# Weighted sums in three blocks over two steps of the attention loop

## The chip, the cores and the metric

The kernel runs on one core of a Trainium2 chip. The metric is device time in microseconds (us) of one execution of the whole program. The engines go by their short names: PE is the matrix engine and PEld its weight loads, DVE the vector engine, ACT the scalar engine, POOL the GpSimd engine, SP the engine that only issues DMAs. PSUM is the memory that PE writes into; it has 8 banks, each of 128 partitions by 512 fp32 columns.

## The reference

The input `x` is 2048 tokens of 256 features, the context 1601 tokens of 256 features. Four layers run in sequence. What matters here is that five attentions with 16 heads of 16 features lie in them:

```python
scores = jnp.einsum('bqhd,bkhd->bhqk', q, k) * scale
w = jax.nn.softmax(scores, axis=-1)
out = jnp.einsum('bhqk,bkhd->bqhd', w, v)
```

Two of them (layer 0 and layer 3) are self-attention over 2048 keys; three (layers 0, 1 and 3) look at the 1601 context tokens. In between lie projections, two feed-forward blocks, an evidence attention with one head, and a block of three experts. Everything is fp32 in and out.

## The kernel before

Each attention is one call of `attention_phase`. The queries are cut into four chunks of 512 and the heads into four groups of four; the 16 pairs of a chunk and a group are the **units** (`NU`). The keys are cut into tiles of 128: 16 tiles for 2048 keys, 13 for 1601 (`KT`). One unit and one key tile make a **step** `G`, so that a phase has 256 or 208 steps, and the five phases have 1136.

For a step PE computes four **scores**, one for each head (`score`, L796 to L805): a matmul of 64 rows by 128 columns of weights, with 512 queries as the moving side. Heads of even and odd number stand in the lower and upper 64 rows of the array. ACT takes the exponential of each into `probs` (L879). Then PE forms the **weighted sums** (`weigh`, L807 to L817): for each of the four heads the values and a block of ones, 32 columns wide, are the weights, and the 512 columns of `probs` the moving side; the four heads write the four 32-partition strips of one PSUM bank, `acc`. These operands are fp32, not the fp32r of the scores, and each such matmul is run as two passes, which is why the trace counts 9088 of them for 1136 steps of four. One call of `weigh` is called a **block** below: eight weight loads and eight matmuls.

The softmax needs the largest score of each query ahead of time. PE computes these scores once more in the other orientation in **pieces** (`take_piece`, L770 to L794), 512 keys at a time, and DVE reduces each to its maximum (L906). A unit has 64 pieces in the long phases, 48 and four short ones (L791, L909) in the others, and one "turn" (a transpose, L776, that DVE takes in two instructions, L894 and L897), whose result goes through DRAM (SP, L748 and L753) into extra rows of the queries of that unit. So PE computes pieces some steps ahead of the scores: about four in each step, and none in the last unit of a phase.

Buffers that tie the engines to each other: the scores have three PSUM banks in turn, so that score h waits for the exponential h-3 (L803). In the last unit four more banks are free, and it waits for h-7. The pieces have four banks, so that piece n waits for the reduction of n-4 (L773). `probs` has two buffers of four heads. A block for step G-1 waits for all four exponentials of G-1 (L811), and, if it is the first of a unit, for the copy of the finished sums out of `acc` (L813, copy in L866). PE runs its instructions in the order in which they were issued.

The order on PE in step G is written out in L849 to L858: score, two pieces, score, score, the remaining pieces, score, and then the block of step G-1:

```python
for j, pieces in ((odd, 2), (1 - odd, 0), (2 + odd, end), (3 - odd, 0)):
    score(U, s, j, h).then_inc(s_st.sem, 1)
    ...
if G:
    weigh(G - 1)
```

`odd` is chosen so that a score and the piece beside it lie in different halves of the array's rows.

Of the kernel before, what the change touches and what calls it, by code (L numbers as in the profile page):

```python
# [17 lines left out]
DH = D // NH  # L18
# [3 lines left out]
CH = 512  # L22
# [5 lines left out]
HG = 4  # L28
# [14 lines left out]
NU = NG * NCH  # L43
# [7 lines left out]
def tile_rows(n, i):  # L51
    return min(P, n - i * P)
# [643 lines left out]
def attention_phase(nc, m, nk, masked, values, operands):  # L696
# [5 lines left out]
    s_st, s_p, s_av, s_acc, s_mx, s_mt, s_nm, s_m1, s_ones, s_mo, s_mi, s_init = (  # L702
        m.sig[n] for n in ("scores_ready", "probs_ready", "av_done", "acc_saved", "max_ready", "max_taken",
                           "maxes_ready", "m_part1", "ones_set", "m_out", "m_in", "constants"))
    s_pr, s_tk, s_vb = (m.sig[n] for n in ("proj_ready", "proj_taken", "v_biased"))
    KT = -(-nk // P)
# [8 lines left out]
    with ExitStack() as ctx:  # L715
# [4 lines left out]
        vst = sb("vst", [P, NT, NH, 2 * DH])  # L720
        probs = sb("probs", [P, 2, HG, CH])
# [4 lines left out]
        acc = ctx.enter_context(nc.psum_tensor(f"at{m.uid}_acc", [P, CH], F32))  # L726
# [3 lines left out]
        def score_bank(h):  # L730

            if h < LAST:
                return scores[:, h % 3, :]
            return mxp[:, (h - LAST) % 7, :] if (h - LAST) % 7 < 4 else scores[:, (h - LAST) % 7 - 4, :]

        def score_user_before(h):

            if h < LAST:
                return h - 3
            return h - 7 if h - LAST >= 7 else LAST - 1 if h - LAST >= 4 else -1  # L740
        block = ctx.enter_context(nc.Block())

        @block.sync
        def _(sp):
            def spread_max(U):

                sp.wait_ge(s_mt.sem, s_mt.at(turns[U] + 1))
                sp.dma_start(m.m_scratch[U % 2].rearrange("a i q -> i a q"), mparts[:, U % 2, :, :].bitcast(F32)  # L748
                             ).then_inc(s_mo.sem, 16)
                sp.wait_ge(s_mo.sem, s_mo.at(16 * (U + 1)))  # L750
                for e in range(HALVES):
                    low = HALF_ROWS * e + MAX_ROW
                    sp.dma_start(qst[low:low + PARTS, U % QRING, :, :].bitcast(F32),  # L753
                                 m.m_scratch[U % 2, :, e * HP * QT:(e + 1) * HP * QT, :].rearrange(
                                     "a (h i) q -> a h (i q)", h=HP)).then_inc(s_mi.sem, 16)

            load_keys(m, sp, kst, 1, nk, s_k[1])
            for u in range(1, QRING):
                load_queries(m, sp, qst, u, s_q[u % QRING])
            for U in range(NU):  # L760
                spread_max(U)
                if 1 <= U and U + 2 < NU:
                    sp.wait_ge(s_st.sem, s_st.at(U * HG * KT))
                    load_queries(m, sp, qst, U + 2, s_q[(U + 2) % QRING])
            sp.wait_ge(s_mi.sem, s_mi.at(32 * NU))


        @block.tensor
        def _(pe):
            def take_piece(n):  # L770

                what, u, *at = stream[n]
                pe.wait_ge(s_mt.sem, s_mt.at(n - 3))  # L773
                if what == "turn":
                    pe.wait_ge(s_nm.sem, s_nm.at(u + 1))
                    last = pe.transpose(mxp[0:items, n % 4, 0:P], mmax[:, u % 2, :, :].rearrange("p e n -> p (e n)"),  # L776
                                        m.ident[:, :])
                else:
                    i, qt, part, e = at
                    c, g = divmod(u, NG)  # L780
                    rows = slice(HALF_ROWS * e, HALF_ROWS * e + MAX_ROW)
                    if n == starts[u]:
                        pe.wait_ge(s_q[u % QRING].sem, s_q[u % QRING].at(16 * LOADS * (u // QRING + 1)))
                        pe.wait_ge(s_k[g // 2].sem, s_k[g // 2].at(16 * LOADS))
                    if what == "part":
                        key, width = whole[part]
                        last = pe.matmul(mxp[:, n % 4, 0:width], qst[rows, u % QRING, i, qt * P:(qt + 1) * P],  # L787
                                         kst[rows, g, i, key:key + width], start=True, stop=True)
                    else:
                        for t in range(QT):  # L790
                            last = pe.matmul(mxp[:, n % 4, t * rest:(t + 1) * rest],  # L791
                                             qst[rows, u % QRING, i, t * P:(t + 1) * P],
                                             kst[rows, g, i, rest_key:nk], start=True, stop=True)
                last.then_inc(s_mx.sem, 1)  # L794

            def score(U, s, j, h):  # L796
                G = U * KT + s
                r = tile_rows(nk, s)
                rows = slice(HALF_ROWS * (j % HALVES), HALF_ROWS * (j % HALVES) + KROWS)
                if h >= LAST and h - LAST < 4:  # L800
                    pe.wait_ge(s_mt.sem, s_mt.at(len(stream)))
                else:
                    pe.wait_ge(s_p.sem, s_p.at(score_user_before(h) + 1))  # L803
                return pe.matmul(score_bank(h)[0:r, :], kst[rows, U % NG, j // 2, s * P:s * P + r],  # L804
                                 qst[rows, U % QRING, j // 2, :], start=True, stop=True)  # L805

            def weigh(G):  # L807
                U, s = divmod(G, KT)
                g = U % NG
                r = tile_rows(nk, s)  # L810
                pe.wait_ge(s_p.sem, s_p.at(HG * (G + 1)))  # L811
                if s == 0:
                    pe.wait_ge(s_acc.sem, s_acc.at(U))  # L813
                for j in range(HG):
                    last = pe.matmul(acc[32 * j:32 * j + 2 * DH, :], vst[0:r, s, g * HG + j, :],  # L815
                                     probs[0:r, G % 2, j, :], start=(s == 0), stop=(s == KT - 1))
                last.then_inc(s_av.sem, 1)  # L817

            def project_v(t):
                pe.wait_ge(s_tk.sem, s_tk.at(t - 2))  # L820
                r = tile_rows(nk, t)
                for k in range(KD):
                    last = pe.matmul(scores[0:r, t % 3, 0:D], v_src[:, k, t * P:t * P + r], vw[:, k, :],  # L823
                                     start=(k == 0), stop=(k == KD - 1))
                last.then_inc(s_pr.sem, 1)

            if masked:
                pe.wait_ge(s_init.sem, s_init.at(NCONST))
            t = 0
            for n in range(FIRST):  # L830
                take_piece(n)
                if n % 3 == 2 and t < KT:
                    project_v(t)
                    t += 1
            assert t == KT
            pe.wait_ge(s_tk.sem, s_tk.at(KT))
            if vb is not None:
                pe.wait_ge(s_vb.sem, s_vb.at(KT))
            pe.wait_ge(s_ones.sem, s_ones.at(1))
            n, h = FIRST, 0  # L840
            for G in range(NU * KT):
                U, s = divmod(G, KT)
                end = min(FIRST + (G + 1) * PER_UNIT // KT, len(stream))
                if s == 0:
                    pe.wait_ge(s_mi.sem, s_mi.at(32 * (U + 1)))
                odd = 1
                if n < end and stream[n][0] != "turn":
                    odd = 1 - stream[n][-1]
                for j, pieces in ((odd, 2), (1 - odd, 0), (2 + odd, end), (3 - odd, 0)):  # L849
                    score(U, s, j, h).then_inc(s_st.sem, 1)  # L850
                    order.append(j)
                    h += 1
                    for _ in range(min(pieces, end - n)):
                        take_piece(n)
                        n += 1
                if G:
                    weigh(G - 1)
            weigh(NU * KT - 1)  # L858


        @block.scalar
# [1125 lines left out]
```

## Time and profile before

| | us |
|---|---|
| median of 3 runs | 4584.85 |
| lowest, highest | 4582.34, 4608.55 |
| the profiled execution, its own time | 4574.38 |
| its span | 4572.6 |
| PE busy | 4243.4 (93%) |
| DVE busy | 3462.5 (76%) |
| ACT busy | 2823.8 (62%) |

The span is that of one profiled execution; 1.8 us of its own time lie outside it. A matmul's busy time includes its way through the array, and matmuls overlap, so that a PE that is busy all the time need not be a PE that could do no more. The granted clock was 0.959 of full speed in the mean.

### The profile page before, as it was taken

Reading aid. Unit: us, or ns where it says so; the run is one execution under the profiler, and the core shown is the slowest. Engines: PE = TensorE matmul, PEld = TensorE weight load, DVE = VectorE, ACT = ScalarE, POOL = GpSimd, SP = SyncE. Lnnn points to the kernel's source line nnn. Section 1 sums busy time; section 2 is a strip of 40 time slices with the busy share of each in tenths; the row PEclk is TensorE's granted clock in tenths of the full one; section 3 lists DMA queues with packets and bytes.
Section 4 is the critical chain, followed back from the end, with each engine's and each line's share of the span. In section 5 each row is a group of like instructions: output and inputs, shape, how many; then the busy total and the mean of one; then the engine's idle time right before and its main releaser. Section 6 shows DMA issues by size and latency. Waiting matters only on the chain. (4 is left out here: it accounts for less than half of the span.)

```text
span 4572.6 us, 64606 instructions
## 1 busy us (share of the span) xinstructions
PE 4243.4 (93%) x24280; PEld 2095.5 (46%) x24280; DVE 3462.5 (76%) x6184; ACT 2823.8 (62%) x5380; POOL 245.6 (5%) x192
## 2 busy tenths in 40 slices
PE   5899999889999898999988999889999987999988
PEld 3433333444444484444446678733333334444447
DVE  5899999489999547999943224579999947999954
ACT  2477777537777643777752324337777762777764
POOL 2000000100000121000010000110000012000012
PEclk8899999989999998999998989989999987999999
DMA  5200000030000003000000010040000004000001
GB/s 190 71 10 12 10 11 9 29 120 13 15 12 12 23 16 116 15 12 12 12 12 29 1 40 1 30 120 12 9 12 12 9 19 131 12 12 15 13 5 39
DMA packets 79333, 143.35 MB, mean 31 GB/s; under 512 B 15629, under 2 KB 33614, under 8 KB 76715
## 3 DMA queue, kind: packets, MB, share of 16 engines
q1 hardware_dynamic: 71144, 119.66, 8.4%
q10 hardware_dynamic: 7878, 19.57, 1.5%
q8 instruction: 192, 3.15, 0.3%
q14 instruction: 119, 0.97, 0.1%
HBM read 94.90 MB, written 44.27 MB: 30 GB/s over the span
## 5 line engine op out<-in xcount | busy, mean ns | idle before, releaser
L906 DVE TENSOR_REDUCE at_mpart<-at_mxp 128x1 f32<-128x512 f32 x4352 | 2706.9, 683 | 220.4 <-PE at_mxp L787 207.5
L879 ACT ACTIVATE at_probs<-at_scores 128x512 f32<-128x512 f32 (+1 forms) x4377 | 2277.8, 607 | 618.2 <-PE at_scores L804 616.7
L804 PE MATMUL at_scores<-qst,kst 64*128 64x512 f32 (+1 forms) x4377 | 1598.0, 450 | 45.9 <-ACT at_probs L879 9.5
L787 PE MATMUL at_mxp<-kst,qst 62*128 62x512 f32 x4352 | 1368.9, 437 | 66.3 <-PEq L472 59.1
L804 PEld LDWEIGHTS at_scores<-qst,kst 64*128 64x128 f32 (+1 forms) x4377 | 719.1, 184 | 1382.4 <-ACT at_probs L879 1277.1
L815 PE MATMUL at_acc<-at_probs,at_vst 128*32 128x512 f32 (+1 forms) x9088 | 1217.9, 608 | 21.8 <-ACT at_probs L879 17.7
L787 PEld LDWEIGHTS at_mxp<-kst,qst 62*128 62x128 f32 x4352 | 723.0, 190 | 223.5 <-DVE at_mpart L906 79.7
L815 PEld LDWEIGHTS at_acc<-at_probs,at_vst 128*32 128x32 f32 (+1 forms) x9088 | 179.3, 108 | 327.8 <-ACT at_probs L879 221.6
L1048 DVE RECIPROCAL op_rd<-op_po 128x16 f32<-128x16 f32 x80 | 18.7, 234 | 210.8 <-PE op_po L1001 210.8
L1742 DVE TENSOR_TENSOR ex_hid_low<-ctxT,ex_hid_high 128x512 fp32r<-128x512 f32 x56 | 38.7, 691 | 138.9 <-ACT ex_hid_high L1677 138.9
L386 POOL TENSOR_SCALAR nm_xn<-x_sb,x_mean_var,nm_rstd 128x256 f32<-128x256 f32 x32 | 41.9, 1319 | 1863.6 <-DVE nm_rstd L367 1863.6
L522 PE MATMUL pj_ps<-attn,w 128*128 128x512 f32 x256 | 123.2, 625 | 15.1 <-DVE attn L558 12.4
L1673 ACT ACTIVATE ctxT<-ex_pu,mod 128x512 f32<-128x512 f32 x56 | 38.5, 688 | 139.4 <-PE ex_pu L1636 120.7
L1212 DVE TENSOR_TENSOR ff_hid_low<-ff_hid,ff_hid_high 128x512 fp32r<-128x512 f32 x64 | 46.6, 728 | 102.8 <-ACT ff_hid_high L1199 102.7
L871 ACT COPY at_vst<-at_scores 128x256 f32<-128x256 f32 (+1 forms) x71 | 26.5, 373 | 140.8 <-PE at_scores L823 140.8
L1192 ACT ACTIVATE ff_hid<-ff_pu,mod 128x512 f32<-128x512 f32 x64 | 44.2, 690 | 103.2 <-PE ff_pu L1151 103.2
L909 DVE TENSOR_REDUCE at_mpart<-at_mxp 128x4 f32<-128x264 f32 x192 | 77.9, 427 | 25.1 <-PE at_mxp L791 25.1
L791 PEld LDWEIGHTS at_mxp<-kst,qst 62*128 62x128 f32 x768 | 92.1, 191 | 9.4 <-DVE at_mpart L906 2.4
L879 ACT ACTIVATE at_probs<-at_mxp 128x512 f32<-128x512 f32 (+1 forms) x167 | 93.4, 756 | 4.4 <-PE at_mxp L804 4.3
L1039 ACT COPY op_aT<-op_pt 128x256 f32<-128x256 f32 x80 | 29.8, 373 | 103.2 <-PE op_pt L1009 103.2
L1334 PE MATMUL ev_po<-ev_probsT,v_sb 128*128 128x512 f32 (+1 forms) x208 | 92.4, 597 | 0.7 <-ACT ev_probsT L1385 0.7
L791 PE MATMUL at_mxp<-kst,qst 62*128 62x66 f32 x768 | 92.3, 265 | 0.0
(232 smaller groups left out, 3735.6 us busy)
## 6 DMA issues: line engine op xcount, KB each, us to landing
q_parts<-pj_parts SPq DMA_DIRECT2D x40, 512.0 KB, 3.9
qst<-q_parts SPq DMA_DIRECT2D x300, 64.0 KB
k_parts<-pj_parts SPq DMA_DIRECT2D x34, 512.0 KB, 3.7
qst<-q_parts SPq DMA_DIRECT2D x300, 32.0 KB
kst<-k_parts ACTq DMA_DIRECT2D x12, 400.2 KB
kst<-k_parts SPq DMA_DIRECT2D x12, 400.2 KB
kst<-k_parts ACTq DMA_DIRECT2D x8, 512.0 KB
kst<-k_parts SPq DMA_DIRECT2D x8, 512.0 KB
```

The costliest lines, as they stand in the source:

```text
L386: nc.gpsimd.tensor_scalar(xn[:, t, :], m.x[:, t, :], m.x_mean_var[:, t, 0:1], rstd[:, t:t + 1], ALU.subtract, ALU.mult).then_inc(s_np.sem, 1)
L522: last = pe.matmul(ps[:, i % 4, 0:n], w[k], x[k], start=(k == 0), stop=(k == KD - 1))
L787: last = pe.matmul(mxp[:, n % 4, 0:width], qst[rows, u % QRING, i, qt * P:(qt + 1) * P], kst[rows, g, i, key:key + width], start=True, sto ...
L791: last = pe.matmul(mxp[:, n % 4, t * rest:(t + 1) * rest], qst[rows, u % QRING, i, t * P:(t + 1) * P], kst[rows, g, i, rest_key:nk], start ...
L804: return pe.matmul(score_bank(h)[0:r, :], kst[rows, U % NG, j // 2, s * P:s * P + r], qst[rows, U % QRING, j // 2, :], start=True, stop=True)
L815: last = pe.matmul(acc[32 * j:32 * j + 2 * DH, :], vst[0:r, s, g * HG + j, :], probs[0:r, G % 2, j, :], start=(s == 0), stop=(s == KT - 1))
L879: nc.scalar.activation(probs[0:r, G % 2, order[h], :], score_bank(h)[0:r, :], ACT.Exp, scale=1.0 / DH ** 0.5).then_inc(s_p.sem, 1)
L906: nc.vector.reduce_max(mpart[:, u % 2, e, i * QT + qt, part:part + 1], mxp[:, n % 4, 0:whole[part][1]], AX).then_inc(s_mt.sem, 1)
L909: nc.vector.reduce_max(mpart[:, u % 2, e, i * QT:(i + 1) * QT, part], mxp[:, n % 4, 0:QT * rest].rearrange("p (t n) -> p t n", n=rest), AX ...
L1192: nc.scalar.activation(hid[:, i % RG, :], pu[:, i % RU, :], ACT.Gelu, bias=cols(m.mod, b1_col + f)).then_inc(s_g.sem, 1)
L1212: nc.vector.tensor_tensor(hr[1][:, i % RG, :], hid[:, i % RG, :], hr[0][:, i % RG, :].bitcast(F32), ALU.subtract).then_inc(s_hl.sem, 1)
L1334: last = pe.matmul(po[:, k, :], m.v[0:r, kt, k * P:(k + 1) * P], probsT[0:r, c % 2, kt, :], start=(kt == 0), stop=(kt == NC2 - 1))
```

## The change

`weigh` gets a range of query columns, and works on those alone. Its waits are made in the call that starts at column 0, and the signal that the sums of the step are done (`s_av`) is given in the call that ends at column 512. The flag that starts an accumulation is set in the first half alone.

In a step of odd number the whole block of step G-1 is issued behind the third score and its piece. In a step of even number it is issued in two halves of 256 columns: one behind the second score and its piece, and one at the end of the step, behind the fourth. The pieces now go one behind each score; where a step has five, two go behind the first. In the last step of a phase an extra whole block stands at the end, as before.

```diff
-            def weigh(G):
+            def weigh(G, q0, q1):
+
                 U, s = divmod(G, KT)
                 g = U % NG
                 r = tile_rows(nk, s)
-                pe.wait_ge(s_p.sem, s_p.at(HG * (G + 1)))
-                if s == 0:
-                    pe.wait_ge(s_acc.sem, s_acc.at(U))
+                queries = slice(q0, q1)
+                if q0 == 0:
+                    pe.wait_ge(s_p.sem, s_p.at(HG * (G + 1)))
+                    if s == 0:
+                        pe.wait_ge(s_acc.sem, s_acc.at(U))
                 for j in range(HG):
-                    last = pe.matmul(acc[32 * j:32 * j + 2 * DH, :], vst[0:r, s, g * HG + j, :],
-                                     probs[0:r, G % 2, j, :], start=(s == 0), stop=(s == KT - 1))
-                last.then_inc(s_av.sem, 1)
+                    last = pe.matmul(acc[32 * j:32 * j + 2 * DH, queries], vst[0:r, s, g * HG + j, :],
+                                     probs[0:r, G % 2, j, queries], start=(s == 0 and q0 == 0),
+                                     stop=(s == KT - 1 and q1 == CH))
+                if q1 == CH:
+                    last.then_inc(s_av.sem, 1)
...
-                for j, pieces in ((odd, 2), (1 - odd, 0), (2 + odd, end), (3 - odd, 0)):
+                first = max(end - n - 3, 1)
+                for j, pieces in ((odd, first), (1 - odd, 1), (2 + odd, 1), (3 - odd, 1)):
                     score(U, s, j, h).then_inc(s_st.sem, 1)
                     order.append(j)
                     h += 1
                     for _ in range(min(pieces, end - n)):
                         take_piece(n)
                         n += 1
-                if G:
-                    weigh(G - 1)
-            weigh(NU * KT - 1)
+                    if G % 2 and j == 2 + odd:
+                        weigh(G - 1, 0, CH)
+                    if G and G % 2 == 0 and j == 1 - odd:
+                        weigh(G - 1, 0, CH // 2)
+                if G and G % 2 == 0:
+                    weigh(G - 1, CH // 2, CH)
+            weigh(NU * KT - 1, 0, CH)
```

## Rows read from the trace of the kernel before

**Rows 1.** The page, busy time of each engine over the whole span.

```profile
PE 4243.4 (93%) x24280; PEld 2095.5 (46%) x24280; DVE 3462.5 (76%) x6184; ACT 2823.8 (62%) x5380; POOL 245.6 (5%) x192
```

**Rows 2.** Who waited for whom: total us, times, longest.

```profile
PEld at_scores L804 <- ACT at_probs L879: 1277.1, 1897, 1.7
...
ACT at_probs L879 <- PE at_scores L804: 616.7, 987, 2.1
...
DVE at_mpart L906 <- PE at_mxp L787: 207.5, 810, 6.0
```

**Rows 3.** Timeline of two steps: start us, us, instructions merged, idle before them.

```profile
588.61 0.18 PEld L804 LDWEIGHTS at_scores<-qst,kst 64*128 64x128 f32 x1 [0.84 <-ACT at_probs L879]
588.61 0.50 PE L804 MATMUL at_scores<-qst,kst 64*128 64x512 f32 x1
...
588.95 0.40 PE L804 MATMUL at_scores<-qst,kst 64*128 64x512 f32 x1
...
589.18 2.48 DVE L906 TENSOR_REDUCE at_mpart<-at_mxp 128x1 f32<-128x512 f32 x4 [0.18 <-PE at_mxp L787]
...
589.21 2.07 ACT L879 ACTIVATE at_probs<-at_scores 128x512 f32<-128x512 f32 x4 [0.60 <-PE at_scores L804]
589.86 0.18 PEld L804 LDWEIGHTS at_scores<-qst,kst 64*128 64x128 f32 x1 [0.48 <-ACT at_probs L879]
...
590.28 0.16 PEld L815 LDWEIGHTS at_acc<-at_probs,at_vst 128*32 128x32 f32 x8 [0.24 <-issue]
590.28 1.06 PE L815 MATMUL at_acc<-at_probs,at_vst 128*32 128x512 f32 x8
591.28 0.18 PEld L804 LDWEIGHTS at_scores<-qst,kst 64*128 64x128 f32 x1 [0.84 <-ACT at_probs L879]
...
591.87 1.08 ACT L879 ACTIVATE at_probs<-at_scores 128x512 f32<-128x512 f32 x2 [0.60 <-PE at_scores L804]
```

**Rows 4.** Groups of instructions by line and shape: count, busy, mean ns.

```profile
L815 PE MATMUL at_acc<-at_probs,at_vst 128*32 128x512 f32 x8704 | 1166.7, 608 | 19.9 <-ACT at_probs L879 15.8 <-ACT attn L866 4.1
...
L1334 PE MATMUL ev_po<-ev_probsT,v_sb 128*128 128x512 f32 x192 | 85.7, 597 | 0.7 <-ACT ev_probsT L1385 0.7
L1018 PE MATMUL op_py<-op_w,op_aT 128*128 128x256 f32 x320 | 82.9, 385 | 8.5 <-POOL op_bb L987 5.5 <-DMA op_bb<-in_L_xcond_ca_proj_b 1.2 <-DMA op_bb<-in_L_xcond_bp 1.0
L909 DVE TENSOR_REDUCE at_mpart<-at_mxp 128x4 f32<-128x264 f32 x192 | 77.9, 427 | 25.1 <-PE at_mxp L791 25.1
```

**Rows 5.** Timeline of the last unit of the first phase.

```profile
835.63 0.16 PEld L815 LDWEIGHTS at_acc<-at_probs,at_vst 128*32 128x32 f32 x8 [0.67 <-ACT at_probs L879]
...
837.60 0.16 PEld L815 LDWEIGHTS at_acc<-at_probs,at_vst 128*32 128x32 f32 x8 [0.67 <-ACT at_probs L879]
...
839.56 0.64 PE L815 MATMUL at_acc<-at_probs,at_vst 128*32 128x512 f32 x4 [0.23 <-ACT at_probs L879]
```

**Rows 6.** The copy out of `acc`, one a unit: first and last start, four windows.

```profile
L866 ACT COPY attn<-at_acc x15: 587/588/617, 228.4 to 831.0; 128x512 f32<-128x512 f32 x15
...
L866 ACT COPY attn<-at_acc x15: 586/588/617, 1039.9 to 1530.0; 128x512 f32<-128x512 f32 x15
...
L866 ACT COPY attn<-at_acc x2: 586/602/617, 831.0 to 862.2; 128x512 f32<-128x512 f32 x2
...
L866 ACT COPY attn<-at_acc x2: 587/602/617, 1530.0 to 1555.0; 128x512 f32<-128x512 f32 x2
```

**Rows 7.** Timeline, DVE around the end of a unit's maxima and the turn.

```profile
602.52 0.69 DVE L906 TENSOR_REDUCE at_mpart<-at_mxp 128x1 f32<-128x512 f32 x1 [0.18 <-PE at_mxp L787]
...
603.38 1.88 DVE L906 TENSOR_REDUCE at_mpart<-at_mxp 128x1 f32<-128x512 f32 x3
...
605.87 4.46 DVE L906 TENSOR_REDUCE at_mpart<-at_mxp 128x1 f32<-128x512 f32 x7
```

**Rows 8.** Timeline, the maxima's way back to the queries, and the next unit's first score.

```profile
607.41 0.53 SPq L753 DMA_DIRECT2D qst<-m_scratch  x2
...
612.92 0.50 PE L804 MATMUL at_scores<-qst,kst 64*128 64x512 f32 x1
```

## The prediction

> **What bounds the kernel now.** The page comes first: PE is busy for 93% of the span, DVE for 76%, ACT for 62% [rows 1]. That is an average over attention and the rest, and a busy PE is not a full one, so it names no bound. The list of waits shows that in attention two engines wait for each other: the scores' weight loads sit 1277.1 us behind exponentials, and ACT 616.7 us behind scores; DVE waits only 207.5 us for pieces [rows 2].
>
> The timeline of a step tells why [rows 3]. The first score's weights load at 588.61; ACT starts its exponential at 589.21, 0.60 later. The fourth score needs the bank of the first, so its load waits until 589.86, 0.65 behind the start of that exponential. The block of weighted sums follows 0.42 behind (590.28), and the next step's first score can load its weights 1.00 behind that (591.28). 0.60 + 0.65 + 0.42 + 1.00 = 2.67, and the next exponential starts at 591.87, 2.66 behind the last: this **loop** over PE and ACT is the whole period. ACT's four exponentials would need 4 x 0.49 = 1.98 (0.49 is (2.07 - 1.08) / 2). DVE has 0.18 to spare: one reduction follows the other in 0.60 ((2.48 - 0.69) / 3, [rows 3, 7]), four take 2.39. The block is the longest link, and nothing of ACT's runs beside its end, because only three scores can be banked ahead.
>
> In units: 14 intervals between copies give 43.04 (16 steps) and 35.01 (13 steps) [rows 6], so 2.69 a step with the extras of a unit. The last unit of a phase, with seven banks and no pieces, is another matter: 31.2 and 25.0 [rows 6], 1.97 from block to block [rows 5], which is ACT at its pace.
>
> **The change, part by part.** It touches 15 of 16 units in one way (15 x 71 = 1065 steps of the five phases) and the last ones in another (71 steps).
>
> *A half block.* The row of 128x512 fp32 matmuls has a mean of 597 ns, that of 128x256 has 385 [rows 4]: 0.212 for 256 columns. A block has two passes, so a half block takes 1.00 - 2 x 0.212 = 0.58 from its load to the next score's. Two halves cost 0.16 more than a whole, and a score whose load had been hidden behind a neighbour now isn't (its matmul shows 0.50 instead of 0.40, [rows 3]). 563 steps are split (127 in each long phase, 103 in each short one): 4504 more matmuls, as many loads. That is PE time that nothing hides if PE is the bound; here it counts only through the loop. By the Trainium skill, TensorE: Matmul & The Clock Gate, section "Wait — 56ns, not 53.3ns?", a matmul can cost about 62 ns of issue when decoded in microcode; eight would need an estimated 0.50 and not 0.42, and the gain below would be some 70 us smaller. The trace speaks against it: four matmuls of a block show 0.64 in all where one has a mean of 0.608, eight loads 0.16 [rows 4, 5], about 0.01 apart.
>
> *The new loop, over two steps.* Zero is the moment when the fourth exponential of an odd step releases PE. The first half block starts. At 0.58 the third score of the even step loads; its exponential starts at 1.18, the fourth at 1.67 (0.49 later; its score came 0.34 behind the third's, as 588.95 behind 588.61). That exponential releases PE at 1.67 + 0.65 = 2.32. PE meanwhile: fourth pair at 0.92, second half block 0.32 later (0.42 less the 0.10 of a hidden load) at 1.24, the odd step's first score at 1.82, its second at 2.16; a third could load at about 2.29, so it is the exponential, at 2.32, that decides. The third score loads at 2.32, the whole block at 2.74, the fourth score at 3.74, its exponential starts at 4.34 and releases PE at 4.99. The loop is **4.99 for two steps** against 5.33: 0.17 less a step, 1065 x 0.17 = **181 us less**.
>
> *Does DVE keep up?* Eight reductions take 4.78 of 4.99. Over a unit it has 64 x 0.60 and 0.26 for the end of the maxima and 0.69 for the turn (603.38 - 602.52 - 0.60 and 605.87 - 603.38 - 3 x 0.60, [rows 7]), 39.4 against a unit of 43.04 - 16 x 0.17 = 40.3; in the short phases 48 x 0.60 + 4 x 0.35 (427 ns [rows 4] less an overlap of 0.08, an estimate) + 0.95 = 31.2 against 32.8. So yes, with 1 us a unit to spare. This is the far end of the gain too: with DVE full, 30 x 3.7 + 45 x 3.9 = 285 us less.
>
> *Pieces one behind each score.* As many as before, beside the same halves of the rows; four banks are about as much buffer as before. Nothing, as long as DVE has the spare time above; without it, the second rival.
>
> *The wait of a unit's first block for the copy.* The copy takes 0.59 [rows 6] on ACT. Before, the block that needs it came a whole step later and did not feel it. Now, where that step is even (every second unit of a short phase), two scores are ahead and two behind it: at most 0.59 for some 23 units, 14 us; where it is odd, the third score and 0.42 lie in between, so about 0.1. On the other side the extra 0.4 that a unit shows beyond 16 x 2.66 may shrink. I take nothing, and keep 14 us for the range.
>
> *The last units.* Here scores run ahead, and the block waits for the fourth exponential only. Before, no score of that step stood behind the block. Now the fourth score (odd) or the third and fourth (even) do, and a loop appears: odd 1.00 + 0.60 + 0.65 = 2.25; even 0.58 + 0.60 + 0.49 + 0.65 = 2.32. Mean 2.29 against 1.97: 71 x 0.32 = **23 us more**.
>
> *SP's queue.* Its DMAs stay where they are. The maxima go back at 607.41 to 607.94, the unit's first score comes at 612.92 [rows 8]; a period shorter by 6% leaves this slack.
>
> **Sum.** -181 + 23 = -158. The profiled execution took 4574.38, so 4416; the median is 10.5 above it, so **4427 us**.
>
> **Bounds.** The half block is what no row shows. From below, half of a whole one, 0.50: the first half shortens the loop by 0.08, 43 us more gain, 4384. From above, as long as a whole one: the first rival. Between these far ends I take 0.58, the value nearest to the 256-column row. If a half costs 0.08 more, 0.66, the loop is 4.99 + 2 x 0.08 - 0.03 = 5.12 (the excess counts twice, once the spare 0.03 of the second half is gone), and 69 us of the gain are lost, with the last units and the copy some 85: 4512.
>
> **Rivals.**
>
> *Slower: a half block costs as much as a whole.* If a block is paced by its sixteen instructions and not by its columns, a half takes 1.00. The loop becomes 4.99 + 2 x 0.42 - 0.03 = 5.80, 0.235 more a step than now, 250 us; the last units 71 x 0.53 = 37. That is 4872. It decides from 0.16 more for each half on (0.74), where gain and loss are even. For it: 1.00 for 16 instructions is 62 ns each, the very figure of the Trainium skill's page on TensorE, same section, if loads were decoded so as well. Against it: the eight loads in 0.16 and the four matmuls 0.01 apart [rows 3, 5], and the 0.212 between the shapes [rows 4]. 0.08, with lesser forms of it.
>
> *No gain: DVE starves at every block.* Each block now shows DVE an idle gap of 0.18 [rows 3], and there are three in two steps: 4.78 + 0.54 = 5.32, the present pace. With the last units 4608. For it: DVE's waits today follow just those blocks. Against it: the gap before a whole block's pieces is 0.42 + 1.00, behind a half it is only 0.32 + 0.58, and pieces are spread out evenly, so that DVE has two or three ahead. 0.11.
>
> *More than forecast: the loop isn't the limit, DVE is.* -285 + 23: 4323. For it: all that stands between is latency between engines. Against it: today's loop closes to 0.01. 0.08.
>
> *The change doesn't do what it says:* the order on PE is the order written, so no more than 0.01.
>
> **Chances.** Forecast with its bounds (4384 to 4512) 0.66; more gain 0.08; a smaller gain (4512 to 4539) 0.06; DVE starving 0.11; slower 0.08 and the remnant 0.01. About 1%, 46 us, is what a measurement can tell from no change. Below 4539: 0.66 + 0.08 + 0.06 = 0.80. Within 1%: most of the starving case, 0.11. Slower: 0.09. The range of 8 in 10 is **4375 to 4535**: it takes in the bounds and part of the cases beside them.
>
> **What would show it.** The `at_acc` matmuls are 13592 instead of 9088, the 256-column ones at about 0.40 each, and a half block's load stands 0.58 ahead of the next score's. Copies come 40.3 and 32.8 apart, and 36.6 and 29.7 in the last units. ACT's exponentials in an even step break into two and two, behind the half block. DVE's idle time in attention falls below today's 207.5. It is wrong if a half block takes over 0.66, if DVE shows idle time behind each of three blocks, or if ACT waits for something other than the third score of an even step and the fourth of an odd.

## The result

| | before | after |
|---|---|---|
| median, us | 4584.46 (4 runs) | 4421.06 (4 runs) |
| lowest to highest | 4582.34 to 4608.55 | 4415.55 to 4433.55 |
| ratio, 95% interval | | 0.9637 (0.9604 to 0.9670) |

The forecast was 4427, 158 us less; measured are 163 us less. The profiled execution after the change is the slowest of the four, 4433.55 with a span of 4431.8.

### The profile page after: what moved, and what is told of

It reads as the page before. It is cut to its first block and busy times, and to the rows that moved or that the text cites. A ratio compares the mean times of both kernels' runs of the same rounds, so it can differ in the third digit from the quotient of the medians.

```text
span 4431.8 us, 73614 instructions
## 1 busy us (share of the span) xinstructions
PE 4046.0 (91%) x28784; PEld 2007.7 (45%) x28784; DVE 3421.4 (77%) x6184; ACT 2880.5 (65%) x5380; POOL 245.1 (6%) x192
## 5 line engine op out<-in xcount | busy, mean ns | idle before, releaser
L916 DVE TENSOR_REDUCE at_mpart<-at_mxp 128x1 f32<-128x512 f32 x4352 | 2668.7, 681 | 122.0 <-PE at_mxp L787 116.1
L889 ACT ACTIVATE at_probs<-at_scores 128x512 f32<-128x512 f32 (+1 forms) x4377 | 2329.7, 598 | 395.9 <-PE at_scores L804 384.6
L787 PE MATMUL at_mxp<-kst,qst 62*128 62x512 f32 x4352 | 1510.1, 451 | 63.6 <-PEq L472 59.4
L804 PE MATMUL at_scores<-qst,kst 64*128 64x512 f32 (+1 forms) x4377 | 1491.2, 439 | 4.3 <-ACT at_probs L889 4.3
L818 PE MATMUL at_acc<-at_probs,at_vst 128*32 128x256 f32 (+3 forms) x13592 | 1337.1, 465 | 124.4 <-ACT at_probs L889 101.6
L804 PEld LDWEIGHTS at_scores<-qst,kst 64*128 64x128 f32 (+1 forms) x4377 | 688.9, 184 | 1001.9 <-ACT at_probs L889 897.6
L787 PEld LDWEIGHTS at_mxp<-kst,qst 62*128 62x128 f32 x4352 | 693.2, 190 | 150.7 <-issue 70.9
L818 PEld LDWEIGHTS at_acc<-at_probs,at_vst 128*32 128x32 f32 (+1 forms) x13592 | 270.0, 108 | 709.8 <-ACT at_probs L889 380.5
L881 ACT COPY at_vst<-at_scores 128x256 f32<-128x256 f32 (+1 forms) x71 | 26.5, 373 | 169.1 <-PE at_scores L828 169.1
L791 PEld LDWEIGHTS at_mxp<-kst,qst 62*128 62x128 f32 x768 | 95.1, 194 | 11.0 <-DVE at_mpart L916 3.4
L1409 ACT ACTIVATE ev_probs<-ev_ps,ev_nb 128x1601 f32<-128x1601 f32 x16 | 25.6, 1597 | 104.3 <-DVE ev_nb L1379 104.3
```

The lines of the kernel that those rows point to most:

```text
L791: last = pe.matmul(mxp[:, n % 4, t * rest:(t + 1) * rest], qst[rows, u % QRING, i, t * P:(t + 1) * P], kst[rows, g, i, rest_key:nk], start ...
L818: last = pe.matmul(acc[32 * j:32 * j + 2 * DH, queries], vst[0:r, s, g * HG + j, :], probs[0:r, G % 2, j, queries], start=(s == 0 and q0 = ...
L889: nc.scalar.activation(probs[0:r, G % 2, order[h], :], score_bank(h)[0:r, :], ACT.Exp, scale=1.0 / DH ** 0.5).then_inc(s_p.sem, 1)
L916: nc.vector.reduce_max(mpart[:, u % 2, e, i * QT + qt, part:part + 1], mxp[:, n % 4, 0:whole[part][1]], AX).then_inc(s_mt.sem, 1)
```

## The profile after

First the page's busy times, the counterpart of [rows 1]:

```profile
PE 4046.0 (91%) x28784; PEld 2007.7 (45%) x28784; DVE 3421.4 (77%) x6184; ACT 2880.5 (65%) x5380; POOL 245.1 (6%) x192
```

PE has 4504 instructions more, as counted, and yet is busy for 197 us less. A busy time counts every stretch in which some matmul is under way, so it is no measure of work; why it fell isn't shown, and nothing below rests on it. The list of waits, against [rows 2]:

```profile
PEld at_scores L804 <- ACT at_probs L889: 897.6, 1621, 1.7
...
ACT at_probs L889 <- PE at_scores L804: 385.5, 1479, 1.9
...
DVE at_mpart L916 <- PE at_mxp L787: 116.1, 182, 6.0
```

All three fell: 1277 to 898, 617 to 386, 208 to 116. DVE didn't starve. Now two steps of the timeline, against [rows 3] (start us, us, instructions merged, idle before):

```profile
591.75 0.64 PE L818 MATMUL at_acc<-at_probs,at_vst 128*32 128x256 f32 x8 [0.21 <-ACT at_probs L889]
...
592.32 0.18 PEld L804 LDWEIGHTS at_scores<-qst,kst 64*128 64x128 f32 x1 [0.41 <-ACT at_probs L889]
...
592.86 1.09 ACT L889 ACTIVATE at_probs<-at_scores 128x512 f32<-128x512 f32 x2 [0.18 <-PE at_scores L804]
592.99 0.16 PEld L818 LDWEIGHTS at_acc<-at_probs,at_vst 128*32 128x32 f32 x8 [0.37 <-issue]
...
593.56 0.18 PEld L804 LDWEIGHTS at_scores<-qst,kst 64*128 64x128 f32 x1 [0.41 <-ACT at_probs L889]
...
593.90 0.63 PE L804 MATMUL at_scores<-qst,kst 64*128 64x512 f32 x2
594.00 0.18 PEld L787 LDWEIGHTS at_mxp<-kst,qst 62*128 62x128 f32 x1
594.14 0.40 PE L787 MATMUL at_mxp<-kst,qst 62*128 62x512 f32 x1
594.15 1.57 ACT L889 ACTIVATE at_probs<-at_scores 128x512 f32<-128x512 f32 x3 [0.21 <-PE at_scores L804]
594.47 0.16 PEld L818 LDWEIGHTS at_acc<-at_probs,at_vst 128*32 128x32 f32 x8 [0.29 <-issue]
...
595.46 0.18 PEld L804 LDWEIGHTS at_scores<-qst,kst 64*128 64x128 f32 x1 [0.84 <-ACT at_probs L889]
...
596.00 1.57 ACT L889 ACTIVATE at_probs<-at_scores 128x512 f32<-128x512 f32 x3 [0.27 <-PE at_scores L804]
...
596.64 0.16 PEld L818 LDWEIGHTS at_acc<-at_probs,at_vst 128*32 128x32 f32 x8 [0.65 <-ACT at_probs L889]
596.64 0.64 PE L818 MATMUL at_acc<-at_probs,at_vst 128*32 128x256 f32 x8 [0.21 <-ACT at_probs L889]
597.21 0.18 PEld L804 LDWEIGHTS at_scores<-qst,kst 64*128 64x128 f32 x1 [0.41 <-ACT at_probs L889]
...
597.75 0.60 ACT L889 ACTIVATE at_probs<-at_scores 128x512 f32<-128x512 f32 x1 [0.18 <-PE at_scores L804]
```

At 594.47 the whole block of the odd step starts, 0.99 later the fourth score loads, its exponential starts at 596.00 and releases the first half block at 596.64, whose third score can load 0.57 later (597.21) and start its exponential at 597.75. The third exponential of the even step before started at 592.86, so two steps take 4.89.

One place in the middle decides more than it seems. The fourth exponential of the even step starts at 593.35 and frees the third score of the odd step 0.65 later, at 594.00, when the weights of the piece beside it load. But PE is still taking in the pair before (593.90), so the matmuls of score and piece start only at 594.14, 0.24 behind that pair, and the whole block 0.33 behind them. From the first half block at 591.75 to the whole block at 594.47, then, PE runs on its own order without waiting for an exponential: 0.57 + 0.67 + 0.57 + 0.91 = 2.72. The way over the exponentials would have led to 2.67 (0.57 + 0.54 + 0.49 + 0.65 + 0.42). The two are nearly level, and PE's own is the longer by 0.05.

The groups, against [rows 4]: the 256-column ones have a mean of 392 ns.

```profile
L818 PE MATMUL at_acc<-at_probs,at_vst 128*32 128x256 f32 x8672 | 694.6, 392 | 118.0 <-ACT at_probs L889 98.2 <-ACT attn L876 19.5
L818 PE MATMUL at_acc<-at_probs,at_vst 128*32 128x512 f32 x4368 | 586.8, 609 | 4.3 <-ACT at_probs L889 1.4 <-ACT attn L876 1.0
```

The copies of the sums, against [rows 6]: 39.91 us a unit ((788.8 - 230.0) / 14) and 32.87 ((1469.7 - 1009.5) / 14), where it was 43.04 and 35.01; the last units take 35.0 and 28.3, where it was 31.2 and 25.0.

```profile
L876 ACT COPY attn<-at_acc x15: 592/592/593, 230.0 to 788.8; 128x512 f32<-128x512 f32 x15
...
L876 ACT COPY attn<-at_acc x15: 579/580/593, 1009.5 to 1469.7; 128x512 f32<-128x512 f32 x15
...
L876 ACT COPY attn<-at_acc x2: 586/589/592, 788.8 to 823.8; 128x512 f32<-128x512 f32 x2
...
L876 ACT COPY attn<-at_acc x2: 579/582/586, 1469.7 to 1498.0; 128x512 f32<-128x512 f32 x2
```

**Why the two spans differ by less than the medians.** From the first exponential to the start of the last copy, the five attentions together took 3023.8 us before and 2851.4 after: 172 less. All the rest, which has the same code in both, took 1548.8 and 1580.4. That goes with the clock, as the stretch between the first and the second attention shows, first of before, then of after (columns: length, busy us of PE, PEld, DVE, ACT, POOL with counts, granted clock, DMA share, GB/s):

```profile
862.30:1002.30 140.00, 113.65 (x433) 69.21 (x433) 109.26 (x234) 34.22 (x69) 22.14 (x7) 0.86 0.39 121
```

```profile
823.80:974.10 150.30, 123.41 (x432) 73.72 (x432) 109.65 (x234) 34.16 (x69) 22.13 (x7) 0.81 0.36 112
```

The same instructions, 10 us apart, with more time at the lower of the two clock levels (1.2 and 2.4 GHz) in the second. In the 14 profiled executions of this study this rest lies between 1539 and 1580 us, with 314 to 399 us of it at 1.2 GHz. Nearly all that varies are five stretches, each from the first reduction of a piece to the first exponential of its attention: 228 us before and 256 after, 28 of the 32 us between the two, with 62 us more of them at 1.2 GHz. What is left is 1321 to 1328 us in all 14. So the attention's own time and the copies are the sharper measure below, and differences of under 10 us in a median say little.

## The experiments

Two theories stood at the beginning. The **loop theory** is that of the prediction: the period is a chain over PE and ACT, and the change shortens it because only half a block stands between the fourth exponential of an odd step and the scores behind it. The **rivals**: the gain comes from feeding DVE more evenly, or merely from the block's place in the middle of a step, or DVE is the limit after the change.

### The changed kernel again

> The changed kernel once more, as a base for the others of this group. All theories: 4415 to 4435 us, copies out of acc 39.87 us apart in the long phases and 33.2 and 32.5 in turn in the short ones.

Measured: 4419.53, ratio 0.9640 (0.9617 to 0.9663), the attentions 2849.7 us. The base holds.

### The pieces alone

```diff
-                if G and G % 2 == 0:
-                    weigh(G - 1, CH // 2, CH)
+                if G:
+                    weigh(G - 1, 0, CH)
```

(and the calls inside the loop taken out; the pieces stay one behind each score)

> The block is whole and at the end of every step, as before the change; only the pieces are placed one behind each score. Loop theory (the link from the first exponential over the fourth score and the block sets the period): nothing changes, copies 43.0 us apart, 4575 to 4595 us. Rival (the even spacing of the pieces feeds DVE better and brings part of the gain): copies under 42 us apart, below 4550 us.

Measured: 4583.38, ratio 0.9999 (0.9986 to 1.0012), copies 43.0 apart:

```profile
L872 ACT COPY attn<-at_acc x15: 585/587/620, 236.6 to 839.2; 128x512 f32<-128x512 f32 x15
```

The even spacing of the pieces by itself is worth nothing. The rival falls.

### The whole block in the middle, no halves

```diff
-                    if G % 2 and j == 2 + odd:
+                    if G and j == 2 + odd:
                         weigh(G - 1, 0, CH)
-                    if G and G % 2 == 0 and j == 1 - odd:
-                        weigh(G - 1, 0, CH // 2)
-                if G and G % 2 == 0:
-                    weigh(G - 1, CH // 2, CH)
```

> The block is whole and stands behind the third score in every step, none is split. Loop theory: from the fourth exponential of a step over the next third score (0.47 us to the block), the block (0.99), the fourth score (0.54) and back (0.65) is 2.65 us, the period of before; in the last units 0.99 + 0.54 + 0.65 = 2.18 instead of 1.97, 15 us in all. Copies 43 apart, 4590 to 4615 us. Rival (it is the place in the middle of the step that brings the gain, the halves are only ballast): copies near or under 40 apart, 4380 to 4430 us.

Measured: 4557.57, ratio 0.9934 (0.9910 to 0.9959), copies 42.1 and 34.3 apart, but for three units that ran partly at 1.2 GHz. Most of the gain is missing, so the place alone doesn't make it. But it is 0.7% faster than before, where no gain was expected. Its timeline:

```profile
601.09 0.18 PEld L804 LDWEIGHTS at_scores<-qst,kst 64*128 64x128 f32 x1 [0.84 <-ACT at_probs L885]
...
601.63 2.06 ACT L885 ACTIVATE at_probs<-at_scores 128x512 f32<-128x512 f32 x4 [0.54 <-PE at_scores L804]
602.27 0.18 PEld L804 LDWEIGHTS at_scores<-qst,kst 64*128 64x128 f32 x1 [0.65 <-ACT at_probs L885]
...
602.71 0.16 PEld L818 LDWEIGHTS at_acc<-at_probs,at_vst 128*32 128x32 f32 x8 [0.24 <-ACT at_probs L885]
603.70 0.18 PEld L804 LDWEIGHTS at_scores<-qst,kst 64*128 64x128 f32 x1 [0.84 <-ACT at_probs L885]
```

0.54 + 0.64 + 0.44 + 0.99 = 2.61: the loop has the same links as before, but the way from the score's load to the exponential is 0.54 and not the 0.60 of [rows 3]. The exponential in this loop is the fourth of a step; before, it was the first. This is taken up below.

### What cutting costs by itself

```diff
                 if G:
-                    weigh(G - 1)
+                    weigh(G - 1, 0, CH // 2)
+                    weigh(G - 1, CH // 2, CH)
```

(the order of before)

> The order of before, but the block at the end of each step is cut into two halves, one right behind the other: it measures what cutting costs by itself. If a half costs 0.57 us as the trace of the changed kernel shows, the period of 2.66 becomes about 2.80, copies 45.3 us apart, some 4740 us. If the second half needs no new switch of the array, only the fill, less: 43.5 to 44.5. Rival (a block is paced by its instructions): 2.00 for two halves, period 3.6, over 5500 us.

Measured: 4593.76 in its one run, copies 43.1 and 35.05 apart (one unit of 41.2 at a lowered clock left out): all estimates were too high.

```profile
600.30 0.59 PEld L818 LDWEIGHTS at_acc<-at_probs,at_vst 128*32 128x32 f32 x16 [0.25 <-ACT at_probs L885]
601.30 0.18 PEld L804 LDWEIGHTS at_scores<-qst,kst 64*128 64x128 f32 x1 [0.41 <-ACT at_probs L885]
```

The 32 instructions of two halves take 1.00 from the first load to the next score's, just as the 16 of a whole. Cutting costs nothing here. Two halves apart take 1.14 and two together 1.00, so what makes a half cost 0.57 and not 0.50 is paid once each time PE goes over from scores to a block and back. The "slower" rival of the prediction, a block paced by its instructions, is refuted: at 62 ns for each of 32, it would be 1.98.

### Halves in every step

```diff
-                    if G % 2 and j == 2 + odd:
-                        weigh(G - 1, 0, CH)
-                    if G and G % 2 == 0 and j == 1 - odd:
+                    if G and j == 1 - odd:
                         weigh(G - 1, 0, CH // 2)
-                if G and G % 2 == 0:
+                if G:
                     weigh(G - 1, CH // 2, CH)
```

> Halves behind the second and the fourth score in every step. Loop theory: 0.65 + 0.57 + 0.54 + 0.49 = 2.25 us a step, so the loop over ACT is no longer the limit; PE needs twice (0.34 + 0.32 + 0.57) = 2.46 and DVE 39.35 us for 16 steps, 31.2 for 13. Copies 39.4 to 39.9 apart in long phases, 32.0 to 32.4 in short ones (the changed kernel: 39.87, 32.85), the last units 36 and 29.5 (35.0, 28.3): 4385 to 4410 us. Rival (more cuts cost more PE time than they give): copies over 40.5, above 4440 us.

Measured: 4473.93, ratio 0.9754 (0.9739 to 0.9768), copies 40.6 and 33.8 apart. Slower than the change by 1.2%: the expectation was wrong and its rival right. The weight loads of PE:

```profile
601.10 0.18 PEld L804 LDWEIGHTS at_scores<-qst,kst 64*128 64x128 f32 x1 [0.41 <-ACT at_probs L887]
...
601.77 0.16 PEld L818 LDWEIGHTS at_acc<-at_probs,at_vst 128*32 128x32 f32 x8 [0.37 <-ACT at_probs L887]
602.34 0.18 PEld L804 LDWEIGHTS at_scores<-qst,kst 64*128 64x128 f32 x1 [0.41 <-ACT at_probs L887]
...
603.01 0.16 PEld L818 LDWEIGHTS at_acc<-at_probs,at_vst 128*32 128x32 f32 x8 [0.37 <-issue]
603.58 0.18 PEld L804 LDWEIGHTS at_scores<-qst,kst 64*128 64x128 f32 x1 [0.41 <-ACT at_probs L887]
```

Every section is 0.67 + 0.57 = 1.24 (601.10, 602.34, 603.58), and in the first attention a score starts 0.39 to 0.86 us behind the end of the exponential that frees its bank (medians of the four scores of a step): it isn't the exponentials that hold PE up. PE is full, at 2.48 a step and 39.7 for 16. I had 2.46, so that was right; what was missed is the 0.9 us a unit on top (1.5 in the short phases). The starts of the fourth exponentials show where it lies in a long unit: the step with the turn takes 2.86, the one with five pieces 2.70, and the one with the unit's first block, which waits for the copy, 2.81, in place of 2.48. No run took them away singly.

### The last units as before

```diff
-                    if G % 2 and j == 2 + odd:
+                    if G % 2 and j == 2 + odd and U < NU - 1:
                         weigh(G - 1, 0, CH)
-                    if G and G % 2 == 0 and j == 1 - odd:
+                    if G and G % 2 == 0 and j == 1 - odd and U < NU - 1:
                         weigh(G - 1, 0, CH // 2)
-                if G and G % 2 == 0:
+                if G and G % 2 == 0 and U < NU - 1:
                     weigh(G - 1, CH // 2, CH)
+                if U == NU - 1:
+                    weigh(G - 1, 0, CH)
```

> The changed kernel, but in the last unit of each phase the block is whole and at the end of each step, as before the change. Loop theory: the last units go back from 35.0 and 28.3 us to 31.2 and 25.1, 17 us less in all, the other units stay as they are: 4400 to 4410 us where the changed kernel has about 4421. Rival (the last units are longer for another reason, the spare banks say): no change.

Measured: 4396.46, ratio 0.9581 (0.9562 to 0.9600). The last units are back at 31.2 and 25.1:

```profile
L878 ACT COPY attn<-at_acc x2: 586/608/630, 785.5 to 816.7; 128x512 f32<-128x512 f32 x2
...
L878 ACT COPY attn<-at_acc x2: 586/602/617, 1456.5 to 1481.6; 128x512 f32<-128x512 f32 x2
```

The attentions take 2828.2 instead of the 2849.7 of `after_again`: 21 less, 17 for the five units and the rest for two of them that met a lowered clock in the profile of `after_again`. The price of the change in the last units is shown, and this version beats both kernels.

The same for the kernel with halves in every step:

> Halves in every step, but whole blocks at the end of the steps in the last unit: both of the others of this group together. Loop theory: 4365 to 4390 us, the fastest so far. Rival: as halves_every.

Measured: 4453.14, ratio 0.9706 (0.9690 to 0.9723), 21 us below the version with halves everywhere, by the same step (31.2 and 25.1 for the last units); not the fastest and 63 us above the expected range, because of the miss above.

### Is DVE the limit now?

```diff
-                    nc.vector.reduce_max(..., mxp[:, n % 4, 0:whole[part][1]],
+                    nc.vector.reduce_max(..., mxp[:, n % 4, 0:whole[part][1] // 2],
```

(DVE leaves out half of the columns of each 512-wide piece, so the kernel's result isn't the attention's; ACT's scale is set from 1 / sqrt(16) to 0.001, to keep the exponentials finite)

> The changed kernel, but DVE's maxima are taken over half of the columns of each piece (the other half is left out, and the exponentials have a scale of 0.001 so that they stay finite). DVE needs about 0.33 us for one instead of 0.60. Loop theory: eight steps' links of 4.90 us for two steps stay, a unit is at least 39.2 us, so copies 39.2 to 39.7 apart where they are 39.87 now, under 20 us less in all. Rival (DVE is the limit of the changed kernel): copies under 38.5 apart, 4380 us or less.

Measured: one run of 4388.85. The attentions take 2847.8 against 2849.7, and the copies are where they were:

```profile
L876 ACT COPY attn<-at_acc x15: 592/592/592, 223.3 to 781.1; 128x512 f32<-128x512 f32 x15
```

(781.1 - 223.3) / 14 = 39.84. A reduction went from 681 to 415 ns, DVE now stands idle three times in two steps (1055 us behind pieces in all), and the units didn't get shorter. In the units DVE isn't the limit.

The total is 31 us lower all the same, and that isn't in the attentions as counted here. Of the 26.5 us between the profiled executions of `after_again` and of this run, 26.4 lie in the stretches ahead of the first exponentials (241.2 to 214.8 us), where DVE reduces the first 71 to 84 pieces of each attention. The one of the fourth attention took 42.7 us here and 49.3 at the least in the 13 other profiles. So DVE does set the pace there, at least in part; this run also had 23 us less of these stretches at 1.2 GHz, and it is one run only.

### Where the cut lies

Both are `last_whole` with another column for the cut:

```diff
-                        weigh(G - 1, 0, CH // 2)
+                        weigh(G - 1, 0, 384)
...
-                    weigh(G - 1, CH // 2, CH)
+                    weigh(G - 1, 384, CH)
```

> Whole blocks in the last units (as last_whole); elsewhere the split block is cut at column 384 instead of 256, so that the part behind the second score has 384 columns and that at the end of the step 128. Loop theory: the first part lies between the fourth exponential and the third score, so two steps take 4.90 + 0.21 = 5.11 us; copies 41.4 to 41.7 apart, the short ones about 34.2; 4396 + 65 to 100. Rival (what counts is PE's time, the sum of both parts): copies 39.87 and 32.85 as at 256.

> As cut384, but cut at column 128: the first part has 128 columns, the second 384. Loop theory: the way over the exponentials gets 0.21 shorter, but the way over PE alone (first part, 0.34, 0.32, second part, 0.34, 0.23) keeps its 2.27 us and decides then; it was level with the other at 256. So no change: copies 39.7 to 39.9 apart, 4390 to 4405 us. Rival (only the first part is on the path that sets the period): 4.69 for two steps, DVE then decides at 39.4 and 31.2, 4320 to 4340 us.

Measured: cut at 384, 4479.50 in two runs, ratio 0.9772 (0.9736 to 0.9807), copies 41.14 and 33.76 apart in the mean. Cut at 128, 4386.88, ratio 0.9570 (0.9547 to 0.9593), copies 39.79 and 32.80 (`last_whole`: 39.89 and 32.87). So the sum of the parts isn't what counts: with the same work on PE, a longer first part costs 1.25 us a unit, and a shorter one gives 0.1, next to nothing.

Two steps take 5.07 with the cut at 384, 4.89 at 256 and 4.88 at 128. Of the expected 0.21 at 384 came 0.18: the 0.05 by which PE's own way is the longer at 256 has to be used up before the exponentials decide, and leaves 0.16. In the cut at 384 the third score of an odd step starts 0.05 (a median) behind the end of the exponential that frees it, where it is 0.20 at 256 and 0.41 at 128. The two ways are nearly level at 256, as forecast, and at 128 PE's is the only one that counts. ACT shows it for the cut at 128:

```profile
594.82 2.63 ACT L891 ACTIVATE at_probs<-at_scores 128x512 f32<-128x512 f32 x5 [0.25 <-PE at_scores L804]
597.87 1.58 ACT L891 ACTIVATE at_probs<-at_scores 128x512 f32<-128x512 f32 x3 [0.43 <-PE at_scores L804]
```

With 128 columns first, five exponentials run through in a row, and ACT's wait has gone to behind the longer second part.

### The 0.06 us of a step's first exponential

```diff
             for G in range(NU * KT):
                 ...
-                act.wait_ge(s_av.sem, s_av.at(G - 1))
                 for h in range(HG * G, HG * G + HG):
                     act.wait_ge(s_st.sem, s_st.at(h + 1))
```

> The kernel before, but without ACT's wait for the weighted sums ahead of a step's first exponential; the wait for that step's first score, which PE computes behind those sums, stands for it. It tests why a step's first exponential starts 0.60 us behind its score's weight load, and others 0.54. If it is the second wait: the loop of 2.66 us becomes 2.60, copies 42.1 and 34.3 apart, 65 us less, about 4520 us. Rival (the 0.06 belongs to a score that stands first behind a block): no change, 4575 to 4595.

> last_whole without the same wait. In the two-step loop the exponentials that count are the third of an even step and the fourth of an odd one, which have no second wait: copies 39.87 and 32.85 as with it, 4390 to 4405 us. Rival (ACT's extra wait costs wherever it stands): as many steps times 0.06 less, 4330 to 4350 us.

Measured: the kernel before, 4526.08, ratio 0.9873 (0.9848 to 0.9898), copies 42.2 and 34.3 apart; `last_whole`, 4383.27, ratio 0.9560 (0.9538 to 0.9582), copies 39.88 and 32.86, the attentions 2828.2 us with and without. From the timeline of the first:

```profile
595.06 0.18 PEld L804 LDWEIGHTS at_scores<-qst,kst 64*128 64x128 f32 x1 [0.84 <-ACT at_probs L878]
...
595.60 2.07 ACT L878 ACTIVATE at_probs<-at_scores 128x512 f32<-128x512 f32 x4 [0.54 <-PE at_scores L804]
```

0.54 for a first exponential, once it has one wait. That it stands first behind a block isn't the cause. The trace tells what is: with two waits, the one for the score stands ahead of the ACTIVATE as an instruction of its own, and the exponential starts 0.082 us behind the score's signal (the median over 169 steps), with one wait 0.022. The other wait was over long before, at 591.39 for the exponential of 591.87 in [rows 3]. So the second wait cost 0.06 where the loop ran over it: units are 0.84 and 0.70 us shorter, 0.05 for each of the 1065 steps, 57 us in all. (The attentions fell by 62, from 3023.8 to 2961.2, because one unit of the kernel before ran 6 us longer at a lowered clock.) It was 65 that were expected, and 55 by the medians. In the changed kernel the second wait stands beside the loop and costs nothing there. The 13 us between the medians of `last_whole` with and without the wait come from different groups of runs and are in the rest, not in the attentions (1571 and 1554 in the profiles).

## Why the prediction was right

**The bound.** The loop 0.60 + 0.65 + 0.42 + 1.00 was the period. Taking 0.06 out of one link took 0.05 out of the period; spreading the pieces took nothing, and neither did halving DVE's work in the changed kernel.

**The half block.** 0.58 forecast, 0.57 measured; by a mean of 392 ns against 385 for the row it was taken from. It is dearer than half a block for the change of scores to block and back, and not for the cut.

**The new loop.** 4.99 forecast, 4.89 measured. Two links, each a score's load to its exponential, are 0.54 and not 0.60: I had taken 0.60 from a first exponential, which has a second wait, and used it for a third and a fourth. Against it goes 0.47 instead of 0.42 from the third score's load to the whole block, because there PE's own order decides and not the exponential: the prediction had them at 2.29 and 2.32 and gave it to the exponential, and it is the other way round, by 0.05. Units: 40.3 forecast and 39.9 measured in the long phases, 32.8 and 32.9 in the short ones, 190 us less and not 181. ACT also waits 0.21 for the first score of an odd step (594.15), which the prediction counted among the signs of being wrong; that wait is off the path that sets the period.

**The extras of a unit** did not stay as they were: eight loops are 39.1, so 0.8 is left in a long unit, where it was 0.5 (43.04 less 16 x 2.66). From one fourth exponential to the next an even step takes 2.25 and an odd one 2.64; on top of that a long unit has 0.40 in the step of the turn, 0.24 in the one with five pieces and 0.10 in the one with its first block. In the short phases units of 33.2 and 32.5 alternate. The longer ones are those whose first block falls in an even step, as a half one that waits for the copy: that step takes 2.81, 0.56 more, which in some 23 units is 13 us, against the 14 that the prediction kept for its range and left out of its sum. But more of their length comes from the turn and the short pieces. In these units they fall in odd steps and cost 0.33 to 0.39 each; in the shorter units they fall in even ones, where the turn costs 0.10 and the others nothing.

**DVE keeps up**: yes; its waits fell from 208 to 116 us.

**The last units**: 23 us more forecast, 17 measured (2 x 3.8 + 3 x 3.2). The loop named is there, at 4.42 for two steps instead of 4.57, again by the 0.06. Its first half block loads at 800.54, the next one of its kind at 804.96:

```profile
800.54 0.16 PEld L818 LDWEIGHTS at_acc<-at_probs,at_vst 128*32 128x32 f32 x8 [0.89 <-ACT at_probs L889]
...
804.96 0.16 PEld L818 LDWEIGHTS at_acc<-at_probs,at_vst 128*32 128x32 f32 x8 [0.89 <-ACT at_probs L889]
```

**The sum.** 190 less and 17 more is 173 less by units; the attentions' own time fell by 172, the medians by 163, and the forecast said 158. The 10 us between attention and median are of the size by which the untouched rest wanders. That the number came within 5 us is therefore partly luck: two misses (the loop too long by 9 us in all, the last units too dear by 6) went one way, and the rest of the program the other. The granted clock fits that, 0.952 to 0.955 in the four runs of `after_again` and 0.955 to 0.959 in the 13 of the kernel before beside them, but only the profiled runs show where the time went.

## What to carry to other kernels

When two engines wait for each other and neither is full, write the loop down link by link from the timeline, and ask of a long piece of work not how long it is but how much of it stands between two waits; cutting every second block in two gained 3.6% here, with more instructions than before. The same cut goes too far once the engine is full, because each change of work has its fixed price; here the engine's own order was already the longer way by 0.05 us in part of the loop. And a part of the loop that has other conditions (here the last units, with spare buffers) wants its old order: that gave another 0.6%.

## What the runs showed of the hardware

A second wait ahead of an ACT instruction costs 0.06 us (0.60 against 0.54 from load to exponential, 0.082 against 0.022 from the signal), even when it was over long before: 1.3% of this kernel while it stood in the loop.

Two half blocks one behind the other take as long as a whole (32 instructions and 16, 1.00 us both). With scores between them each takes 0.57, 0.07 more than half of a whole, and the score behind it no longer has its weight load hidden (0.50 for its matmul instead of 0.40).

The rest of the program, whose code is the same in all kernels but the one with halved maxima, takes 1549 to 1580 us in 13 profiled executions, with 314 to 399 us of it at 1.2 GHz. The stretches ahead of the first exponentials vary from 228 to 256 us, and all else only from 1321 to 1328.
